# Attention scores in plain fp32 on two 64-row halves, and a new order on all engines

### What is the reference?

```python
h = layernorm(x) * (1 + ca) + sa                       # ca, sa, ... from silu(c) @ wmod
q_sem, q_geo = h @ Wq_sem, rope(h @ Wq_geo)            # 16 heads, 32 + 32
k_sem, k_geo = h @ Wk_sem, rope(h @ Wk_geo)            # 4 heads, 32 + 32
k, v = pool(k), pool(v)                                # first 128 tokens -> 2 block means, last 128 kept: 130 keys
scores = (q_sem @ k_sem2.T + q_geo @ k_geo2.T) / sqrt(32) * exp(logit_scale)[head]
probs = softmax(where(k_pos <= pos, scores, -1e9))
x = x + ga * ((probs @ v) @ Wo)
h = layernorm(x) * (1 + cb) + sb
basis = silu(h @ w_gate) * (h @ w_up)                  # 8 bases of 128
w8 = top-4 expert weights @ mix(amplitudes)            # 128 experts
x = x + gb * ((sum_k w8[k] * basis[k]) @ w_down + shared_ffn(h))
```

### What was edited?

The scores become plain fp32 matmuls. A round r holds two groups; each head's 64 query features and its 64 key features lie on one half of the array's rows, so the keys need no zero pads. A mask matmul writes each of the round's two banks, and four matmuls of 130 columns add to them. The scale of the queries is no longer multiplied into their weights; it is applied where the transposed queries leave PSUM, half on ScalarE and half on VectorE. The high and low parts of queries and keys go away, and one maximum can cover a round. The filler matmuls go from 11 ahead of the modulation to 19, and four single ones follow among the transposes and key projections. The order of the calls is new on TensorE, GpSimd, ScalarE and VectorE.

```diff
-SCORE_BANKS = [[A0, A1, A2, A3, AO, A0, A1, AO], [A0, A1, A2, A0, A1, A2, A0, A1]]
+SCORE_PAIRS = [[(A2, A3), (A0, A1), (A3, AO), (A0, A1)], [(A0, A1), (A2, A0), (A1, A2), (A0, A1)]]
...
-        kT_h, kT_l = sb("kT_h", [P, 2, 2, NK], F32R), sb("kT_l", [P, 2, 2, NK], F32R)
-        qT_h, qT_l = [[sb(n, [P, 8, P], F32R), w[:, 1].rearrange("p (g n) -> p g n", n=P)]
-                      for n, w in (("qT_h", wq_h), ("qT_l", wq_l))]
+        kT = sb("kT", [P, B, 2, NK])
+        qT = [sb(f"qT{b}", [P, 8, P]) for b in range(B)]
...
             inverse_std(1)
-            scale_queries(1)
-            low_wo(0)
             turned_queries(0)
             pooled_value_columns()
             low_gu(0)
+            even_rows()
+            low_gu(1)
             pooled_value_copies(0)
+            normalise(0, 0)
             rows_127()
-            even_rows()
-            normalise(0, 0)
-            low_gu(1)
             pooled_value_copies(1)
             normalise(0, 1)
             ln2(0)
+            low_wo(0)
+            ln2(1)
             low_gu(2)
-            ln2(1)
+            low_gu(3)
             low_wo(1)
+            low_gu(4)
             normalise(1, 0)
-            low_gu(3)
-            low_gu(4)
             ln2(2)
+            mix_sum(0, 2)
             normalise(1, 1)
...
-            def scores(b, g):
-                if g == 0:
+            def exps_of(b, bank, r):
+                return max((2 * q + s for q in range(r) for s in range(2) if SCORE_PAIRS[b][q][s] == bank), default=-1) + 1
+            def scores(b, r):
+                if r == 0:
                     if b == 0:
                         pe.wait_ge(S["mask_done"], 1)
-                        pe.wait_ge(S["pads_done"], 1)
-                    pe.wait_ge(S["kT_lo"], b + 1)
-                    pe.wait_ge(S["kp_lo"], b + 1)
-                    pe.wait_ge(S["qT_lo"], 2 * b + 2)
-                before = [f for f in range(g) if SCORE_BANKS[b][f] == SCORE_BANKS[b][g]]
-                if before:
-                    pe.wait_ge(S["exp_done"], 8 * b + before[-1] + 1)
-                elif b:
-                    pe.wait_ge(S["exp_done"], 8 * b)
-                elif SCORE_BANKS[b][g] == AO:
-                    pe.wait_ge(S["vpx_ready"], B)
-                elif SCORE_BANKS[b][g] == A3:
-                    pe.wait_ge(S["q127_read"], 1)
-                o = ps[:, SCORE_BANKS[b][g], 0:2 * NK].rearrange("p (s k) -> p s k", k=NK)
-                pe.matmul(o, id16[:], mask16[:], start=True, stop=False)
-                mm3(o, qT_h[b][:, g, :], qT_l[b][:, g, :], kT_h[:, g // 4], kT_l[:, g // 4], False, True
-                    ).then_inc(S["s_ps"], 1)
+                        pe.wait_ge(S["kT_pooled"], 1)
+                    else:
+                        pe.wait_ge(S["exp_done"], 8)
+                    pe.wait_ge(S["kT_ready"], b + 1)
+                if r == 0:
+                    pe.wait_ge(S["qT_low"], b + 1)
+                elif r == 1:
+                    pe.wait_ge(S["qT_high"], b + 1)
+                for bank in SCORE_PAIRS[b][r]:
+                    n = exps_of(b, bank, r)
+                    if n:
+                        pe.wait_ge(S["exp_done"], 8 * b + n)
+                    elif b == 0 and bank == A3:
+                        pe.wait_ge(S["q127_read"], 1)
+                    elif b == 0 and bank == AO:
+                        pe.wait_ge(S["vpx_ready"], B)
+                    pe.matmul(ps[:, bank, 0:2 * NK], id16[:], mask16[:].rearrange("p s k -> p (s k)"), start=True, stop=True)
+                for u in range(2):
+                    g = 2 * r + u
+                    for s in range(2):
+                        half = slice(64 * s, 64 * s + 64)
+                        ins = pe.matmul(ps[:, SCORE_PAIRS[b][r][s], NK * u:NK * u + NK], qT[b][half, g, :],
+                                        kT[half, b, g // 4, :], start=False, stop=True, skip_group_check=True)
+                ins.then_inc(S["s_ps"], 1)
...
-            keep_busy(11)
+            keep_busy(15)
+            keep_busy(1)
+            keep_busy(1)
+            keep_busy(1)
+            keep_busy(1)
             modulation_attention()
             to_features(0)
+            keep_busy(1)
+            keep_busy(1)
             to_features(1)
+            keep_busy(1)
             project_kv(0)
             project_kv(1)
             to_features(2)
             to_features(3)
+            keep_busy(1)
             pool_columns(0)
             project_kv(2)
-            project_kv(3)
             project_q(0)
             pool_columns(1)
+            modulation_rows()
             pool_values()
-            modulation_rows()
             query_127()
+            keys_T(0)
             queries_T(0)
-            keys_T(0)
+            query_127_T()
+            turn_back()
             pooled_value_rows()
-            turn_back()
-            modulation_T()
-            query_127_T()
+            project_kv(3)
             scores(0, 0)
             scores(0, 1)
+            modulation_T()
+            score_difference()
+            project_q(1)
             scores(0, 2)
-            score_difference()
             scores(0, 3)
-            scores(0, 4)
-            project_q(1)
-            scores(0, 5)
-            scores(0, 6)
+            probs_T(0, 0, 0)
+            pooled_T(0, 0)
             first_rows()
-            probs_T(0, 0, 0)
-            scores(0, 7)
-            pooled_T(0, 0)
             queries_T(1)
             probs_T(0, 0, 1)
+            pooled_T(0, 1)
             spread_rows(0)
-            pooled_T(0, 1)
-            spread_rows(1)
+            values(0, 0)
             keys_T(1)
             probs_T(0, 1, 0)
-            values(0, 0)
             scores(1, 0)
             f_features(0)
...
+                act.copy(kT[:, b, :, 0:P], ps[:, A2, 0:256].rearrange("p (t k) -> p t k", t=2)).then_inc(S["kT_ready"], 1)
+            def pooled_keys():
+                act.wait_ge(S["kdiff"], 1)
+                act.copy(kT[:, :, :, P:NK], kps[:].rearrange("p t b k -> p b t k")).then_inc(S["kT_pooled"], 1)
+            def low_q(b):
+                act.wait_ge(S["qscale_ready"], 1)
+                act.wait_ge(S["qT_ps"], 2 * b + 1)
+                for g in range(4):
+                    ins = act.activation(qT[b][:, g, :], ps[:, QUERY_BANK[b], P * g:P * g + P], ACT.Copy,
+                                         scale=qscale[:, g:g + 1])
+                ins.then_inc(S["qT_low"], 1)
+            def exps(b, n):
+                r, s = n // 2, n % 2
+                act.wait_ge(S["nmax_ready"], 4 * b + r + 1)
+                if b and n == 0:
...
+            def high_q(b):
+                ve.wait_ge(S["qT_ps"], 2 * b + 2)
+                ve.tensor_tensor(qT[b][:, 4:8, :], ps[:, QUERY_BANK[b] + 1, :].rearrange("p (j k) -> p j k", j=4),
+                                 qscale[:, 4:8].unsqueeze(2).to_broadcast([P, 4, P]), ALU.mult).then_inc(S["qT_high"], 1)
+            def maxima(b, r):
+                ve.wait_ge(S["s_ps"], 4 * b + r + 1)
+                if b and r == 0:
+                    ve.wait_ge(S["exp_done"], 8)
+                first, second = SCORE_PAIRS[b][r]
+                parts = ((first, 0, 2),) if second == first + 1 else ((first, 0, 1), (second, 1, 1))
+                for bank, s, n in parts:
+                    c = 4 * r + 2 * s
+                    ins = ve.tensor_reduce(nmax[:, c:c + 2 * n].rearrange("p (s u) -> p s u", s=n),
+                                           ps[:, bank:bank + n, 0:2 * NK].rearrange("p s (u k) -> p s u k", k=NK),
+                                           X, ALU.max, negate=True)
+                ins.then_inc(S["nmax_ready"], 1)
```

More of the change, by code:

```diff
@@ L125, in build @@
         condT = sb("condT", [P, 2, 32])
-        lse = sb("lse", [P, 2, H])
+        lse = sb("lse", [P, H])
+        qscale = sb("qscale", [P, 8])
         bst = sb("bst", [P, NT, 6])
@@ L162, in build @@
         pT = sb("pT", [P, 2, 2, 4 * P])
-        oT_h, oT_l = [w[:, 0].rearrange("p (g n) -> p g n", n=P) for w in (wq_h, wq_l)]
+        oT_h, oT_l = sb("oT_h", [P, 8, P], F32R), sb("oT_l", [P, 8, P], F32R)
         vrep = sb("vrep", [P, 2, B, 4, NP, 16])
@@ L324, in low_gu @@
                 low(S["gu_hi"], k + 1, wgu_l[:, k], wgu_f[:, k], wgu_h[:, k], S["gu_lo"])
[L326 to L335, removed]
             def pooled_value_copies(b):
@@ L686, in probs_T @@
                 pe.wait_ge(S["p_ready"], n + 1)
+                if b == 0:
+                    pe.wait_ge(S["exp_done"], exps_of(b, A3, 4))
                 if n:
@@ L694, in pooled_T @@
                 pe.wait_ge(S["pp_ready"], 2 * b + t + 1)
-                pe.wait_ge(S["exp_done"], 8 * b + 1 + max(g for g in range(8) if SCORE_BANKS[b][g] == A2))
+                pe.wait_ge(S["exp_done"], 8 * b + exps_of(b, A2, 4))
                 if t:
@@ L866, in _ @@
-            scores(1, 2)
-            values(0, 1)
-            scores(1, 3)
             f_chunk(0, 0)
```

(300 more changed lines are left out.)

59 lines of the change are left out of this document (22 added, 37 removed).

### What does the profiler show before the change?

The page is one execution under the profiler, slowest core; times in us unless marked ns, Lnnn a source line. Parts: engine busy times, 40 slices in busy tenths (PEclk is TensorE's granted clock), DMA queues, the critical chain, the costliest instruction groups (busy, mean ns, idle before and its releaser), DMA issues.

```text
span 115.2 us, 1819 instructions; the slowest of 8 cores (112.5 to 115.2 us)
## 1 busy us (share of the span) xinstructions
PE 100.6 (87%) x539; PEld 72.0 (63%) x539; DVE 83.2 (72%) x265; ACT 58.8 (51%) x186; POOL 57.8 (50%) x84
## 2 busy tenths in 40 slices
PE   5739999989979985499999995999999989999880
PEld 2239636445766554147679992578598968887650
DVE  0165684799599996599967389985487994979852
ACT  5000907432899899636795891458061335332320
POOL 4033070083956999993099617298502470256220
PEclk9975559999999999859999999999999999999996
DMA  2999999999500032000000000000000001001002
GB/s 50 209 308 369 268 248 267 392 295 300 198 3 3 1 107 75 0 6 0 0 3 0 0 3 0 6 0 0 0 3 0 0 0 51 0 0 46 0 0 91
DMA packets 4013, 9.51 MB, mean 83 GB/s; under 512 B 418, under 2 KB 2082, under 8 KB 3876
## 3 DMA queue, kind: packets, MB, share of 16 engines
q1 hardware_dynamic: 4004, 9.40, 27.0%
HBM read 8.87 MB, written 0.53 MB: 82 GB/s over the span
## 4 chain that ended last, share of the span: by engine, by line
PE 56%; DVE 23%; POOL 7%; DMA 5%; issue 4%; ACT 3%; SPq 1%; DVEq 0%
PE ps L474 10%; PE ps L476 8%; PE ps L475 8%; PE ps L537 7%; DMA wmod<-in_mod 5%; PE ps L714 3%; DVE wmod L1517 3%; PE ps L498 3%; DVE x L1444 3%; DVE wmod L1507 2%; POOL wgu_l L317 2%; PE ps L690 2%; DVE ht L1301 2%; PE ps L752 2%; DVE xh L1469 2%
## 5 line engine op out<-in xcount | busy, mean ns | idle before, releaser
L474 PE MATMUL ps<-wgu_h,fh 128*128 128x512 f32 x40 | 17.0, 425 | 0.1
L476 PE MATMUL ps<-wgu_h,fl 128*128 128x512 f32 x40 | 15.8, 395 | 0.0
L475 PE MATMUL ps<-wgu_l,fh 128*128 128x512 f32 x40 | 15.7, 393 | 0.0
L1090 ACT ACTIVATE wmod<-ps 128x256 f32<-128x256 f32 x20 | 7.8, 391 | 12.4 <-PE ps L476 12.4
L317 POOL TENSOR_TENSOR wgu_l<-wgu_in,wgu_h 128x1024 fp32r<-128x1024 f32 x5 | 12.3, 2457 | 3.5 <-ACT wgu_h L935 3.5
L1004 ACT ACTIVATE probs<-ps,nmax 128x130 f32<-128x130 f32 x32 | 11.5, 380 | 3.9 <-DVE nmax L1416 3.9
L1517 DVE SCALAR_TENSOR_TENSOR wmod<-wmod,w,ps 128x128 f32<-128x128 f32 x32 | 9.7, 345 | 0.6
L1507 DVE SCALAR_TENSOR_TENSOR wmod<-wmod,ps 128x256 f32<-128x256 f32 x20 | 8.2, 412 | 1.8 <-ACT wmod L1090 1.8
L537 PE MATMUL ps<-wkv,hf 128*128 128x256 f32 (+1 forms) x16 | 8.5, 687 | 0.4 <-ACT hf L961 0.4
L474 PEld LDWEIGHTS ps<-wgu_h,fh 128*128 128x128 f32 x40 | 7.6, 189 | 1.8 <-DVE wmod L1517 0.6
L476 PEld LDWEIGHTS ps<-wgu_h,fl 128*128 128x128 f32 x40 | 7.5, 188 | 1.7
(11 more groups left out here) (221 smaller groups left out, 283.6 us busy)
## 6 DMA issues: line engine op xcount, KB each, us to landing
wgu_in<-in_wgu SPq DMA_DIRECT2D x5, 512.0 KB, 17.3
wq_in<-in_q SPq DMA_DIRECT2D x2, 512.0 KB, 9.1
wmod<-in_mod SPq DMA_DIRECT2D x1, 1024.0 KB, 12.7
wo<-in_wo SPq DMA_DIRECT2D x2, 512.0 KB, 14.2
x<-in_x SPq DMA_DIRECT2D x2, 256.0 KB, 5.4
wmod<-in_mod SPq DMA_DIRECT2D x1, 512.0 KB, 5.8
wkv<-in_kv SPq DMA_DIRECT2D x1, 512.0 KB, 8.0
gates<-gates_rows SPq DMA_DIRECT2D x2, 256.0 KB, 3.3
```

Of the source, the lines that this page charges most:

```text
L474: pe.matmul(out_, lh, rh, start=start, stop=False)
L475: pe.matmul(out_, lh, rl, start=False, stop=False)
L476: return pe.matmul(out_, ll, rh, start=False, stop=stop)
L1090: act.activation(th[slot(n)], ps[:, CHUNK_BANKS[slot(n)], 0:256], ACT.Tanh, scale=0.5).then_inc(S["th_ready"], 1)
```

### How long did it take before?

| | |
|---|---|
| time, median of 2 runs | 116.76 us (116.08 to 117.43) |
| the profiled execution's own time | 117.25 us |
| its span, slowest core | 115.2 us (cores 112.5 to 115.2) |
| TensorE matmul busy (PE) | 100.6 us (87%) |
| VectorE (DVE) | 83.2 us (72%) |
| ScalarE (ACT) | 58.8 us (51%) |
| GpSimd (POOL) | 57.8 us (50%) |
| chain that ended last | PE 56%, DVE 23%, POOL 7%, DMA 5%, issue 4%, ACT 3% |

### What was expected?

Three stretches with different limits: TensorE's low clock from 12 to 18 us, GpSimd from 39 to 48 us, TensorE in the second sequence's scores. Gains of 2, 2, 1 and 2.3 us sum to 7.3 of 116.8: 109.5 us, range 105.5 to 114.5.

### What happened to the run time?

Run time went down by 4.6%.

The changed kernel takes 111.75 us (median of 11 runs, 111.14 to 113.16) against 117.27 us for the kernel before on the same chip (median of 10). The ratio is 0.954, 95% interval 0.95 to 0.958: 5.4 us, or 4.6%, faster (117.27 x 0.046). Some runs, here and in the experiments, are disturbed (single dies held at a lower clock, or a run over 1.5% above the fastest of its kernel) and are left out where times are compared, which leaves one time for four of the six experiments; of profiles taken in such a run (all experiments but the one without the new fillers) only medians of the cores, or single cores that were not held, are read.

A forecast was written before the change was run, and what follows sets the result against it.

The forecast's parts named there:

- The early clock: TensorE from 12 to 18 us, granted clock 0.53: new fillers around the key and value matmuls hold the clock, 2 us gained.
- The scores: Score matmuls on TensorE: 32 plain products replace 16 three-product groups, 4.6 us less, 2.3 us of it where TensorE limits.
- The low part between GpSimd's normalisations: GpSimd, 39 to 48 us: the second gate-up chunk's 2.77 us low part moves ahead of the first softmax normalisation, 2 us gained.
- A shorter way to the first scores: Ahead of the first scores: without the subtractions on VectorE the way is shorter, about 1 us gained.
- the new order of the feed-forward part: Feed-forward chunks: their new order makes new waits, one of several risks together ending at about 119 us; slower by over 2%: 0.07.

### Why was the prediction right in direction and range, and what it missed?

The prediction was 109.5 us (105.5 to 114.5); 111.75 us were measured. The main cause of the gain is that TensorE keeps its clock early and waits less behind that, and not that the scores became cheaper. Of 5.2 us between the median spans of the cores, 2.8 us are there when the first scores start, and these need the new fillers: without them the changed kernel starts its scores only 0.1 us earlier than the kernel before, and took 114.40 us. They need the rest of the change as well: with the fillers alone the kernel before starts its scores 0.9 us earlier. Another 1.4 us come from there to the first feed-forward chunk, nearly all by shorter waits (1.2 us on cores whose clock held there in both kernels), 0.8 us among the chunks and 0.2 us behind them. The order of the calls is needed for this: with the new score code and the fillers in the old order the kernel took 119.89 us, slower than the 117.3 us before.

- *The early clock, counted at 2 us: held.* Before, seven of eight cores show a granted clock of 0.50 (the lower of the two levels, 1.2 of 2.4 GHz) for some us between 7 and 18 us, with an idle wait of 1.3 to 2.4 us and sixteen matmuls of two columns around its start; the eighth shows no fall, but its sixteen matmuls took 3.54 us, as on two of the cores that fell (3.49 and 3.55 us). With the fillers six cores wait 0.3 us or less there and keep the clock; the two that still wait 0.9 and 1.0 us are the two that show the fall. Taking them out cost 1.9 us by the ratios of the runs, 2.65 us by the medians.
- *The scores, counted at 2.3 us of 4.6: this is the term that failed.* It added up busy times of groups (0.94 us for three products, 0.33 us for a plain fp32 product) as if each were paid in full. Records of neighbouring matmuls overlap. From start to start a group of two heads cost 0.49 us with its mask, and in the new form a round of two groups costs 0.97 us. TensorE gains nothing by the new form, and the order of the two halves doesn't matter either: with the products of one half after the other a round took 0.98 us.
- *The low part between GpSimd's normalisations, counted at 2 us: it left the chain, but the term was too large.* From the first scores to the second normalisation it takes 12.65 us instead of 13.7, 1.1 us less with all that moved there, as GpSimd now waits 0.9 us for VectorE ahead of its last copy. Putting that one call back cost 2.4 us (114.19 us against 111.75), but that number isn't the size of the step, and its likeness to the 2 us is luck: GpSimd was idle again behind the call. The shift let GpSimd's pooled copies run beside a VectorE addition, which took 1.45 us instead of 0.29, TensorE waited 0.97 us, its clock fell, and the next projection took 1.7 us more.
- *A shorter way to the first scores, counted at 1 us: not seen by itself.* Without the new fillers the first scores start at 31.5 us, against 31.6 before (medians of the cores). With the fillers in both kernels it is 28.8 us against 30.7; whether the shorter way has a part in that isn't shown. With the new score code in the old order and without new fillers the first products started at 31.9 us, against 31.6.
- *What it left out.* The prediction gave the new order of the feed-forward part only a risk. From the first chunk to the last the time fell from 50.0 to 49.2 us; on the slowest core TensorE was busy for all 29 us from 66 to 95 us, where in the kernel before, 4.5 us behind in its work, it was idle for 2.2 us (14 - 12.18 and 15 - 14.64).

The counted 7.3 us less the 2.3 us that weren't there are 5.0 us, close to the measured 5.4; in part this is luck, as the low part brought about half of its term and the chunks gave 0.8 us that weren't counted. The terms aren't additive either: the new fillers alone brought the kernel before only 1.3 us. What stays open: why fillers and order bring more together than each alone, and which single moves of the order carry the rest.

### What carries over to other kernels?

Price a matmul by the distance to the next start on a stretch without idle time, not by a group's busy time or the mean length of its records. Read TensorE's granted clock core by core in short windows: a wait of one or two us can cost more behind it than its own length, and fillers or a moved call that shorten it can pay twice. When a call is moved on GpSimd, look at which VectorE instructions with two SBUF operands it will now run beside. And when a call is put back alone to price a move, look at where the time went: it can be the price of a new collision.

### What did the runs show of the hardware?

The clock's records can miss a fall. In the run without the new fillers one core shows a mean granted clock of 1.000 and is still the slowest, with a span of 112.3 us; its line of the span view and two lines of TensorE's timeline:

```profile
core 5: 112.3 us, clock 1.000
```

```profile
8.24 3.54 PE L485 MATMUL ps<-condT,wmod 128*128 128x2 f32 x16 [2.06 <-DMA wmod<-in_mod]
...
12.95 4.96 PE L524 MATMUL ps<-wkv,hf 128*128 128x256 f32 x8 [0.21 <-ACT hf L945]
```

The same sixteen matmuls take 1.84 us and the same eight records 2.85 us on a core of the change that never fell. One core of the kernel before shows the same: a clock of 1.00 throughout from 6 to 22 us and 3.54 us for the sixteen matmuls. So the lengths have to be read beside the clock. The Trainium skill (TensorE: Matmul & The Clock Gate, section Seeing it yourself) calls the clock's trace events unreliable; the trace agrees.

A plain fp32 product on 64 rows looks a little cheaper than one on 128: eight records of 130 columns took 0.64 us from the first start to the next work (59.01 - 58.37), 0.08 us each, while the router's four records of 128 columns on all rows took 0.37 to 0.55 us on the same core, 0.09 to 0.14 us each, depending on what came next. The Trainium skill (TensorEngine Tiling (Array Packing), section Key Properties) says that different tiles of the array can load weights and multiply in parallel. Whether that is the reason isn't shown: putting the products of one half behind each other left the time as it was.
